# A language-model tower on one NeuronCore: one combination tile of 128 rows for two chunks, three load stages for two, and an earlier place for the table copies

**Trace summary.** How to read it: one execution, slowest core, us unless ns; L and a number is a source line. 1 busy time by engine, 2 the same in 40 slices (tenths; PEclk the granted TensorE clock), 3 DMA queues, 4 the chain that set the end, 5 groups by cost and what they waited for, 6 DMA issues and landing times. The chain is left out here.

```text
span 12745.1 us, 236036 instructions
## 1 busy us (share of the span) xinstructions
PE 11731.4 (92%) x53227; PEld 6588.7 (52%) x53227; DVE 10615.0 (83%) x45616; ACT 6027.5 (47%) x13853; POOL 4811.6 (38%) x5402
## 2 busy tenths in 40 slices
PE   6259999999999999999999999999999999999997
PEld 5134555555555555555555555555555555555554
DVE  2189888888898888988888888888898889889862
ACT  1024454555555554545554555545454545445453
POOL 5254343333434343434343333434343333434320
PEclk9999999999999999999999999999999999999997
DMA  3235555555555555555555555555555555555551
GB/s 81 44 82 134 136 128 138 127 135 131 132 134 132 128 134 128 137 129 132 135 127 136 128 135 129 134 124 135 131 131 135 127 131 133 132 125 140 127 132 48
DMA packets 1598153, 1592.04 MB, mean 125 GB/s; under 512 B 680452, under 2 KB 1453033, under 8 KB 1547241
## 3 DMA queue, kind: packets, MB, share of 16 engines
q1 hardware_dynamic: 1455592, 1290.61, 43.3%
q0 software_dynamic: 141056, 284.50, 9.3%
HBM read 1389.87 MB, written 202.13 MB: 125 GB/s over the span
## 5 line engine op out<-in xcount | busy, mean ns | idle before, releaser
L681 PE MATMUL ps_o<-W,table_s 128*128 128x512 f32 x12288 | 6352.9, 600 | 2.3 <-ACT kv_out L885 2.3
L880 ACT ACTIVATE E<-ps 128x512 f32<-128x512 f32 x6144 | 3613.6, 593 | 3788.6 <-PE ps L665 3736.6
L1123 DVE SCALAR_TENSOR_TENSOR W<-ps,E 128x512 f32<-128x512 f32 x6144 | 4179.5, 680 | 1398.2 <-issue 611.7
L572 POOL DMA_INDIRECT scratch_s<-pick_d,gidx x4096 | 4268.8, 1042 | 1179.6 <-issue 1073.5
L681 PEld LDWEIGHTS ps_o<-W,table_s 128*128 128x128 f32 x12288 | 2381.9, 194 | 474.9 <-issue 90.1
L568 POOL TENSOR_TENSOR order_p<-order_p 128x1 f32<-128x1 f32 x1024 | 280.3, 274 | 6044.5 <-DVE gidx L1426 5850.2
L670 PE MATMUL ps<-scratch_s,sel_d 96*128 96x512 bf16 x6144 | 2376.6, 387 | 168.5 <-DVE W L1123 134.4
L665 PE MATMUL ps<-scratch_s,sel_s 96*128 96x512 bf16 x6144 | 2359.7, 384 | 177.4 <-DMA scratch_s<-rows_d 177.1
L696 PEld LDWEIGHTS ps_g<-gweight,scratch_s 128*128 128x128 f32 x8192 | 1355.3, 199 | 700.6 <-issue 542.1
L665 PEld LDWEIGHTS ps<-scratch_s,sel_s 96*128 96x128 bf16 x6144 | 595.1, 97 | 1716.7 <-issue 1301.4
L670 PEld LDWEIGHTS ps<-scratch_s,sel_d 96*128 96x128 bf16 x6144 | 772.5, 126 | 1307.8 <-DVE W L1123 679.8
(11 more groups left out here) (243 smaller groups left out, 13861.3 us busy)
## 6 DMA issues: line engine op xcount, KB each, us to landing
table_s<-tab_d SPq DMA_DIRECT2D x384, 1024.0 KB
scratch_s<-rows_d SPq DMA_DIRECT2D x1536, 256.0 KB
scratch_s<-rows_d SPq DMA_DIRECT2D x1536, 128.0 KB
rows_d<-rowsT_s SPq DMA_DIRECT2D x128, 768.0 KB
scratch_s<-pick_d,gidx POOLq DMA_INDIRECT x4096, 8.3
kv_c<-kv_d SPq DMA_DIRECT2D x128, 512.0 KB, 10.0
kv_d<-kv_out SPq DMA_DIRECT2D x192, 256.0 KB
kv_d<-kv_g SPq DMA_DIRECT2D x128, 128.0 KB, 1.9
```

Source lines behind the costliest of these rows:

```text
L572: g.indirect_dma_start(picks[:, h, n, :], None, pick_d[h], bass.IndirectOffsetOnAxis(gidx[:, par, at:at + 1], 0)).then_inc(S[f"pick{h}_in{ ...
L681: mm(PO[:, :], table[:, c, :], W[:, j % WD, :], start=c == 0, stop=c == CHUNKS - 1).then_inc(S["pv_done"], 1)
L880: a(E[:, j % ED, :], PS[j % PSN][:, :], ACT.Exp).then_inc(S["exp_ready"], 1)
L1123: v.scalar_tensor_tensor(W[:, j % WD, :], PD[j % PDN][:, :], float(TOPK), E[:, j % ED, :], op0=ALU.is_lt, op1=ALU.mult).then_inc(S["weight ...
```

**Old kernel.**

| what | value |
|---|---|
| time, median of 3 runs | 12,722.92 us (12,712.44 to 12,761.31) |
| the profiled execution: time, span | 12,746.86 us, 12,745.1 us |
| TensorE matmuls, busy share of the span | 92% |
| TensorE weight loads | 52% |
| VectorE | 83% |
| ScalarE | 47% |
| GpSimd | 38% |
| moved by DMA | 1,592 MB |

**Reference program.**

```python
buf = (emb_table[ids] @ w_down + b_down).reshape(-1, 64)        # 16384 rows
for spans in (spans0, spans1, spans2):                          # three rounds of 1024 spans
    comp_out = _compose(buf[idx], pad_mask, wc1, bc1, wc2, bc2)
    buf = buf.at[max(spans) + 1].set(comp_out)                  # scatter into buf
...
# product keys: 8 heads, 64 x 64 keys each, the best 16 pairs of a token and a softmax over them
scores, idx = top_k(einsum('pbnhd,pkhd->pbnhk', q, pk_keys), 16)
final_scores, pk_idx = top_k(scores[0][..., :, None] + scores[1][..., None, :], 16)
k = einsum('bnhk,bnhkd->bnhd', softmax(final_scores), keys_table[ind])
v = einsum('bnhk,bnhkd->bnhd', softmax(final_scores), values_table[ind])
out = softmax(causal(q2 @ k)) @ v @ Wo                          # per head, over 128 tokens
```

**Change tried.** Three things change.

Combo gets 128 rows: 64 of the first key side as before, and two sets of 32 rows of the second. One tile column serves two chunks; sel_s and sel_d get a second version that picks the other set, and chunk_test and chunk_scores take them in turn. The first-side rows are copied two times in place of four, so a half's combo copies are 1 MB. The order of the table's columns within a half follows.

There are three buffers (STAGES) of a half in place of two, the third table buffer and combo buffer in scratch_s. Window after window, stage 0, 1, 2 hold the window's three halves; a load is issued one half earlier (load_ahead). In odd windows the second load is split: the table at once, the combo after rows_w.

Of 33 fences in a full window 29 are taken out, and the wait then stands at the real matmul. Four stay: ahead of the transposes of rwkv (L719) and xn (L727), and ahead of the two groups L773.

Last, pick_d and the tables are issued around the embedded rows: pick_d and heads 0 and 1 ahead of the first half's write, heads 2 and 3 between the halves, heads 4 and 5 behind. The selectors take eight more set-up instructions on GpSimd.

```diff
-        combo = scratch_s[:, 0:8192].bitcast(BF16).rearrange("p (c t) -> p c t", c=CHUNKS)
+        combo = scratch_s[:, 0:STAGES * PAIR_TILES * BT // 2].bitcast(BF16).rearrange(
+            "p (k c t) -> p k c t", k=STAGES, c=PAIR_TILES)
-        table = table_s[:, :].rearrange("p (c d) -> p c d", c=CHUNKS)
+        table = [x.rearrange("p (c d) -> p c d", c=HALF) for x in (
+            table_s[:, 0:HALF * P], table_s[:, HALF * P:2 * HALF * P], scratch_s[:, 12288:12288 + HALF * P])]
...
-            order_tables(0, DENSE)
+            for hf in range(2):
+                order_tables(2 * hf, 2 * hf + 2)
+                sp.wait_ge(S["emb_out"], (P // 8) * (hf + 1))
+                sp.dma_start(buf_d.rearrange("(p j) d -> p (j d)", p=P)[:, hf * 4096:(hf + 1) * 4096],
+                             rowbufs[hf]).then_inc(S["buf_w"], 16)
+            order_tables(4, DENSE)
...
+            def load_ahead(q, par, m, w, rows=True):
+
+                u, head, half, k = ahead(q, par, m)
+                wait(sp, S["pv_done"], PER * w + HALF * q)
+                load_table(head, half, k)
+                if rows:
+                    load_combo(u, half, k)
...
-                    load_next(2, par, m, w, 16 * t + 16 if Tl else 16 * B)
+                    if par == 1:
+                        u, head, half, k = ahead(1, par, m)
+                        sp.wait_ge(S["rows_w"], 16 * t + 16 if Tl else 16 * B)
+                        load_combo(u, half, k)
+                    load_ahead(2, par, m, w)
...
-                mm(PS[j % PSN][:, :], sel_s[:, :], combo[0:ROWS, c, :], start=True, stop=True).then_inc(
+                mm(PS[j % PSN][:, :], sel_s[:, j % 2, :], combo_of(j), start=True, stop=True).then_inc(
                     S["scores_ready"], 1)
...
                     pe.wait_ge(S["xnT_ok"], b + 1)
-                    fence(XA[:, 0:1])
                     mm(XA[:, :], xnT[:, :], pk_m[:, 0:512], start=True, stop=True).then_inc(S["sim_mm"], 1)
```

More of the change, by code:

```diff
@@ L40 @@
 HALF = CHUNKS // 2
+STAGES = 3
+PAIR_TILES = HALF // 2
 PER = CHUNKS * DENSE // BLOCK
@@ L368, in snap, with load_table, load_combo @@
             def snap(value):
                 return value if isinstance(value, int) else sp.snap(value)
-            def load_half(u, head, k, done, rows):
-                wait(sp, S["pv_done"], done)
-                sp.dma_start(table[:, k * HALF:(k + 1) * HALF], tab_d[head, :, k * HALF:(k + 1) * HALF, :]).then_inc(
+            def load_table(head, half, k):
+                sp.dma_start(table[k], tab_d[head, :, half * HALF:(half + 1) * HALF, :]).then_inc(
                     S[f"combo_in{k}"], 16)
-                if k == 0:
-                    sp.wait_ge(S["rows_w"], rows)
+            def load_combo(u, half, k):
+                both = combo[:, k].rearrange("p (gj gi) t -> p gj gi t", gi=NI)
@@ L378, in load_half @@
                 for g in range(NI):
                     src = rows_d[u, g * SIDE0_ROWS:(g + 1) * SIDE0_ROWS, :]
[L380 to L388, removed]
+                    sp.dma_start(both[0:SIDE0_ROWS, :, g, :], src[:, None, :].to_broadcast(
+                        [SIDE0_ROWS, NJ // 4, BT])).then_inc(S[f"combo_in{k}"], 16)
@@ L390, in store_unit @@
+                for n in range(NJ // 2):
+                    lo = SIDE0_ROWS + n % 2 * SIDE1_ROWS
+                    first = SIDE_ROWS + (half * (NJ // 2) + n) * SIDE1_ROWS
+                    src = rows_d[u, first:first + SIDE1_ROWS, :]
+                    sp.dma_start(both[lo:lo + SIDE1_ROWS, n // 2], src[:, None, :].to_broadcast(
+                        [SIDE1_ROWS, NI, BT])).then_inc(S[f"combo_in{k}"], 16)
             def store_unit(m, x):
@@ L397, in store_unit, with ahead @@
                 sp.dma_start(kv_d[bass.ds(at, 1)].rearrange("a p t -> (a p) t"), kv_out[:, :]).then_inc(S["kv_w"], 16)
[L399 to L403, removed]
+            def ahead(q, par, m):
+                x, half = (3 * par + 2 + q) // 2, (par + q) % 2
+                pair, x = (m + 1, x - 3) if x >= 3 else (m, x)
+                return snap(3 * pair + x), snap(pair % 2 * 3 + x), half, (q + 2) % STAGES
+            def load_ahead(q, par, m, w, rows=True):
[4 more added lines that the diff above has]
+                    load_combo(u, half, k)
             def window(t, par, m, F, Tl, Gp, Bb, Ld, Cc, first=False, opening=False, last=False):
@@ L427, in window @@
                     store_unit(m, 1)
-                if Bb:
-                    load_next(1, par, m, w, 16 * t if Tl else 16 * B)
+                if first:
+                    sp.wait_ge(S["tab_w"], TABLES)
+                    sp.wait_ge(S["pk_ok"], 2)
+                if (Bb and not last) or first:
+                    load_ahead(1, par, m, w, rows=par == 0)
                 if F:
@@ L517, in _ @@
                               (sel_d, (3 * CI,), (SIDE0_ROWS + 3 * CJ,))):
[L518 to L523, removed]
+                for x in range(2):
+                    v = m[:, x, :].rearrange("r (j i) -> r j i", i=CI)
+                    for base, pat in [(s, [[0, CJ], [-1, CI]]) for s in s0] + [
+                            (s + x * SIDE1_ROWS, [[-1, CJ], [0, CI]]) for s in s1]:
+                        pool.wait_ge(cs, n)
+                        g.affine_select(out=v, in_=v, pattern=pat, compare_op=ALU.not_equal, fill=1.0,
+                                        base=-base, channel_multiplier=1).then_inc(cs, 1)
+                        n += 1
             pool.wait_ge(S["ids_ok"], 1)
@@ L655, in place_of, with combo_of, table_of @@
                 return (par + j // HALF) % 2 * HALF + j % HALF
+            def combo_of(j):
+                return combo[:, j // HALF, j % HALF // 2, :]
+            def table_of(j):
+                pair, x = j % HALF // 2, j % 2
+                return table[j // HALF][:, (2 * (pair // NI) + x) * NI + pair % NI, :]
             def chunk_scores(j, w, par, m):
@@ L669, in chunk_test @@
                 wait(pe, S["weights_ready"], PER * w + j - PDN + 1)
-                mm(PD[j % PDN][:, :], sel_d[:, :], combo[0:ROWS, place_of(j, par), :], start=True, stop=True).then_inc(
+                mm(PD[j % PDN][:, :], sel_d[:, j % 2, :], combo_of(j), start=True, stop=True).then_inc(
                     S["test_ready"], 1)
@@ L680, in chunk_sum @@
                 pe.wait_ge(S["weights_ready"], PER * w + j + 1)
-                mm(PO[:, :], table[:, c, :], W[:, j % WD, :], start=c == 0, stop=c == CHUNKS - 1).then_inc(
+                mm(PO[:, :], table_of(j), W[:, j % WD, :], start=c == 0, stop=c == CHUNKS - 1).then_inc(
                     S["pv_done"], 1)
@@ L789, in attend @@
                         pe.wait_ge(S["vo_mm"], n + 1)
-                        fence(XC[:, 0:1])
                         for h in range(2):
```

36 lines of the change are left out of this document (9 added, 27 removed).

**Predicted.** TensorE was taken to set the windows' pace, with VectorE 7 us behind, plus load waits and half clock. From 12,746.86 us, 320 + 154 + 122 - 25 = 571 gave 12,176, adjusted to the runs' median 12,150; range 12,030 to 12,380.

**After the run.** Change in run time: -3.9%.

| | time, median of 4 runs | ratio to the kernel before, 95% interval |
|---|---|---|
| kernel before, beside it | 12,730.79 us | |
| changed kernel | 12,233.99 us (12,210.86 to 12,286.99) | 0.9613 [0.9576, 0.9651] |
| changed kernel, again beside the experiments | 12,280.44 us | 0.9615 [0.9599, 0.9631] |

Forecast were 12,150 us, in a range of 12,030 to 12,380. The profiled execution fell from a span of 12,745.1 us to 12,224.0, by 521 where 571 was the sum.

The account below looks back on a forecast made before the run.

Parts of the forecast that it names:

- The waits and the clock: Main windows: smaller combo, loaded a stage earlier, ends TensorE's waits and half clock; 2.6 us x 123 = 320 us, ends 200, 390.
- The tables: Prelude: table copies issued around the embedded rows let row block 0 load at about 482; 122 us gained, ends 100 and 130.
- The rival of the copies that pile up: Prelude: second half's write of embedded rows waits until two heads of copies are through; 2 x 53.8 us lost, 12,260, chance 0.03.
- The fences: Full windows on TensorE: 29 of 33 fences removed, 1.25 us a window after the VectorE discount; 154 us gained, ends 62, 197.
- The attention's loads: Odd windows: these loads stand behind 4.3 MB instead of 3.8; charge 0.4 us in each of 62, 25 us, ends 0, 120.
- What would show it: Signs of right (no rows_d waits, mean clock 0.99 or more, 88 us windows, first h load about 482) or wrong.
- the scores without waits for rows_d: Sign of being right: L665's successor, a new half's first scores, no longer waits for copies from rows_d.
- Windows of 88 us both ways: Sign of being right: odd and even windows alike take 88 us.
- the wait of the attention's first matmul for its loads: Sign of being wrong: TensorE's first attention matmul waits for its loads; no size given for the sign.
- attention late: Rival, odd windows: the longer load chain costs 4 us in each, 62 x 4 = 250 us; 12,375, chance 0.05.
- VectorE takes over: Rival, windows: VectorE keeps them from going under the quiet 89.2 us, so the fences' 154 is lost; 12,305, chance 0.08.
- slower: the clock: Rival, windows: TensorE stands still more often and falls to 1.2 GHz; at mean clock 0.92, 95.5 us and 13,090, chance 0.04.

Follow-up runs that it names:

- run with loads of two stages: Changed kernel with its tile for two chunks, but each load issued one half later, as with two buffers: 12,218.93 us, ratio 0.9570 to the kernel before.
- the faster kernel: Changed kernel with odd windows' third load behind xnT_c and kv_c, and h_c on its own semaphore: 11,990.82 us, 0.9386; with the 29 fences back 12,219.85 us.
- the run with the third load last: Changed kernel with the third load of odd windows issued behind all the attention's loads: 12,075.65 us, ratio 0.9460 to the kernel before.

**Why the prediction was right, and where it was not.**

The sign and the range held, and so did the place, the waits of the even windows. The sum missed by 50 us of span (571, measured 521), although 22 of the 521 lie in windows that it left out. By steps:

**The waits and the clock (320, less 25 for the attention): right.** With the fences left in, the tile and the stages gave 12,745.1 - 12,319.4 - 123 = 303 us, 22 of them ahead of the middle; the steps had 295. The waits of the scores are gone, the clock of the middle rose to 0.99. The run with loads of two stages shows that the smaller tile does most of it.

**The tables (122): right**, 123 to 124. The rival of the copies that pile up fell: the second write left at 264.45, and the last scatter stood at 478.39, 0.3 us later than before. The write landed no later than in the kernel before, here that one (median us to landing in the last column) and then the changed one:

```profile
buf_d<-scratch_s SPq DMA_DIRECT2D x1, 2048.0 KB, 7.6
```

```profile
buf_d<-scratch_s SPq DMA_DIRECT2D x1, 2048.0 KB, 6.6
```

The Trainium skill, "DMA: Bandwidth & Descriptors", section on queues, rings and completion order, states that a DMA engine takes a queue's descriptors in ring order. The trace doesn't speak against that order, only little was queued, as the earlier trace rows had it; at the attention's loads the order in which SyncE issues was felt.

**The fences (154): the step that failed.** Two things in it were wrong. The discount for VectorE was: the stretch of the earlier trace rows, in which VectorE is busy 48.95 of 49.91 us and of whose 0.9 us two thirds were kept, was worth 1.4 us in the faster kernel, and there, with no load late, the fences were worth 224 us in all, beyond the upper end of 197. And the cover was the wrong one. The text asked whether VectorE or an open weight load would eat the gain, and not which transfer had been in time only because TensorE was slower. In the kernel before that was the combo, and the gain was nothing; in the changed kernel it was the attention's kv_c and h_c, and the gain was 44 to 95.

**The attention's loads (25, ends 0 and 120): mis-sized.** Taking them ahead of the third load brought 177 us or more. This and the fences' miss are in part one: in the odd windows these waits took what the fences had saved. The place was named and the sum of bytes was right, but it was set against the old window: in the quiet window 26 us lay between the write of the rows and the attention's fence, and the fences' gain shortens just that: 25.3 here, from 4062.20 to 4087.54, where TensorE began to wait. The last load came 26.7 us after that write (4088.94), where 24.7 had been worked out. The half clock behind a wait, which the step on the combo's waits counted, was left out here. And the landing of the rows takes 6.8 us in that window, 6.4 in the mean of the odd ones, where the earlier trace rows gave 5.4.

**What would show it.** Of the signs of being right, the scores without waits for rows_d, the mean clock and the first load of h (480.52) came. Windows of 88 us both ways did not: only those of the first profile without half clock, 17 odd and 51 even ones, have a mean of 87.94 and 87.90. And one sign of being wrong came, the wait of the attention's first matmul for its loads: *attention late* happened, at 2 to 3 us of its 4, while the waits and the tables held their terms. *VectorE takes over* and *slower: the clock* did not happen. The window of 87.9 us that the latter calls the forecast's is not what the terms give, 92.17 - 2.6 - 1.25 = 88.3; measured were 89.12.

**What to carry to other kernels.**

A saving on the engine that sets the pace was worth its size here only where every transfer that this engine waits for had more slack than the saving; else it turned into a wait of about the same length and, on TensorE, half clock on top: 29 fences a window were worth -0.2%, 0.35% and 1.9% in three kernels whose loads come at different times. So when a step is shortened, list the waits that are zero today, with their margins, and fix the order of the loads first. A semaphore that counts several loads should be waited on by each reader for the loads that it reads: h_c, which TensorE never reads, held it up 62 times in the run with the third load last.

**What the runs showed of the hardware.**

A jump back of TensorE's loop costs it 1.3 to 2.0 us in the mean, with what the clock loses behind it: 58 gaps in a loop of 59 passes, none of them ended by a semaphore. In the kernel before they are not to be seen as such, since the wait for the combo stood at the same border. What TensorE waits for there no run tests by itself. With 29 jumps fewer one of the queues that the page lists as instruction traffic moved 1.46 MB less, here with two windows a pass and then with four:

```profile
q8 instruction: 559, 9.16, 0.3%
```

```profile
q8 instruction: 470, 7.70, 0.3%
```

But the bytes alone don't show the jumps: between the kernel before and the same without fences, whose loops have the same 59 passes, this queue's traffic differs by nearly as much:

```profile
q8 instruction: 562, 9.21, 0.3%
```

```profile
q8 instruction: 478, 7.83, 0.3%
```

The Trainium skill, "Runtime: NRT & Kernel Launch", section on instruction fetch mechanics, states that a taken branch to code outside what the engine has at hand must fetch that code before it goes on. A gap at each jump fits that, with 1.3 us as the smaller price; that it is the code which TensorE waits for is not shown.

The clock fell after short waits: in the changed kernel it was at 0.67 from 4089 to 4094 us, behind a standstill of 1.40 us, and in the run with h_c's own semaphore at 0.57 from 3936 to 3940 us, behind one of 2.92 us.
